# Second attention: all twelve transfers of a quad on SyncE, the keys' low parts on Pool

### Which function is being tuned?

```python
q = hidden_states @ Wq
kv = hidden_states @ Wkv
k, v = jnp.split(kv, 2, axis=-1)
# heads to batch: 2 x 16 sequences of 1024 x 64
scores = jnp.einsum('bid,bjd->bij', q, k) * scale
probs = jax.nn.softmax(scores, axis=2)
out = jnp.einsum('bij,bjd->bid', probs, v)
# batch to heads
return out @ Wo + bo
```

### Which lines change?

SyncE begins all twelve transfers of a quad, on one semaphore per buffer, and Pool begins none. For steps 1 to 15 the keys' low parts are made by Pool as the queries' are, from a copy in float32 that ScalarE makes of the projected piece; the one copy buffer is shared by the four pieces. The first step's pieces stay with VectorE.

```diff
--- before.py
+++ after.py
@@ -692,7 +692,6 @@
     LOAD_AT, SPLIT_AT = 7, 8
 
     AWAY = [(a, c) for a in range(4) for c in range(4) if a != c]
-    BY_SYNC = 8
 
     def unit(self, u):
 
@@ -736,15 +735,15 @@
 
     def low_on_pool(self, s, n):
 
-        return s > 0 and self.KEYS <= n < self.QK
+        return s > 0 and n < self.QK
 
     def copies(self, s, n):
 
-        return QB * (s - 1) + n - self.KEYS + 1
+        return self.QK * (s - 1) + n + 1
 
     def copied_before(self, s, n):
 
-        return (s, n - 1) if n > self.KEYS else (s - 1, self.QK - 1)
+        return (s, n - 1) if n > 0 else (s - 1, self.QK - 1)
 
     def weights_at(self, u, place):
 
@@ -786,7 +785,6 @@
         scores_ready, max_ready, probs_ready = sem("scores_ready"), sem("max_ready"), sem("probs_ready")
         turned_ready, quad_in = sem("turned_ready"), [sem(f"quad_in{i}") for i in range(plan.RING)]
         band_kept = sem("band_kept")
-        quad_in_pool = [sem(f"quad_in_pool{i}") for i in range(plan.RING)]
         values_done, inv_ready, wide_ready = sem("values_done"), sem("inv_ready"), sem("wide_ready")
         spread_ready, spread_taken, attn_ready = sem("spread_ready"), sem("spread_taken"), sem("attn_ready")
         mix_ready, mix_added, x_biased = sem("mix_ready"), sem("mix_added"), sem("x_biased")
@@ -834,7 +832,7 @@
                 sp.wait_ge(turned_ready, QUAD * (m + 1))
                 if m >= plan.RING:
                     sp.wait_ge(values_done, (m - plan.RING) // L1_PER + 1)
-                for a, c in plan.AWAY[:plan.BY_SYNC]:
+                for a, c in plan.AWAY:
                     sp.dma_start(in_place(m, a, c), as_turned(m, a, c)).then_inc(quad_in[m % plan.RING], 16)
 
             for half in range(QB):
@@ -890,8 +888,7 @@
                 s = n // QB
                 if k == 0:
                     for m in (L1_PER * n, L1_PER * n + 1):
-                        pe.wait_ge(quad_in[m % plan.RING], 128 * (m // plan.RING + 1))
-                        pe.wait_ge(quad_in_pool[m % plan.RING], 64 * (m // plan.RING + 1))
+                        pe.wait_ge(quad_in[m % plan.RING], 192 * (m // plan.RING + 1))
                         pe.wait_ge(band_kept, 4 * (m + 1))
                     pe.wait_ge(v_taken, (plan.PIECES - plan.QK) * (s + 1))
                     wait(pe, attn_ready, n)
@@ -965,8 +962,7 @@
                 dve.wait_ge(probs_ready, u + 1)
                 if t == 0 and m >= plan.TURNED:
                     before = m - plan.TURNED
-                    dve.wait_ge(quad_in[before % plan.RING], 128 * (before // plan.RING + 1))
-                    dve.wait_ge(quad_in_pool[before % plan.RING], 64 * (before // plan.RING + 1))
+                    dve.wait_ge(quad_in[before % plan.RING], 192 * (before // plan.RING + 1))
                     dve.wait_ge(band_kept, 4 * (before + 1))
                 nc.vector.transpose(turned[:, m % plan.TURNED, :, :, t, :],
                                     probs[:, u % plan.PROBS, :].rearrange("p (k c i) -> p c k i", c=4, i=32)).then_inc(turned_ready, 1)
@@ -1098,8 +1094,6 @@
                 pool.wait_ge(turned_ready, QUAD * (m + 1))
                 if m >= plan.RING:
                     pool.wait_ge(values_done, (m - plan.RING) // L1_PER + 1)
-                for a, c in plan.AWAY[plan.BY_SYNC:]:
-                    nc.gpsimd.dma_start(in_place(m, a, c), as_turned(m, a, c)).then_inc(quad_in_pool[m % plan.RING], 16)
                 for a in range(4):
                     nc.gpsimd.tensor_copy(in_place(m, a, a), as_turned(m, a, a)).then_inc(band_kept, 1)
                 pool.wait_ge(band_kept, 4 * (m + 1))
```

### What does the profiler show before the change?

How to read it: one execution, slowest core, us unless ns; L and a number is a source line. 1 busy time by engine, 2 the same in 40 slices (tenths; PEclk the granted TensorE clock), 3 DMA queues, 4 the chain that set the end, 5 groups by cost and what they waited for, 6 DMA issues and landing times. The chain is left out here.

```text
span 1431.8 us, 20360 instructions
## 1 busy us (share of the span) xinstructions
PE 1273.7 (89%) x6408; PEld 770.4 (54%) x6408; DVE 1242.2 (87%) x2063; ACT 815.1 (57%) x1354; POOL 609.9 (43%) x729
## 2 busy tenths in 40 slices
PE   5989999987669999999999999999996489999998
PEld 3434444443445455454554554554542468888886
DVE  6878888753698999999999999999994779999998
ACT  2156666663465566666666665666652256666665
POOL 3312222111255677666766667676664011111110
PEclk9989999996789999999999999999998689999999
DMA  6701111000156667766676676677654067667672
GB/s 190 252 17 45 31 31 31 1 2 1 30 149 157 163 160 184 184 168 163 164 180 168 172 179 159 159 188 180 168 151 114 17 154 169 146 156 158 144 160 64
DMA packets 69802, 182.97 MB, mean 128 GB/s; under 512 B 17984, under 2 KB 27840, under 8 KB 65536
## 3 DMA queue, kind: packets, MB, share of 16 engines
q1 hardware_dynamic: 57264, 148.04, 41.5%
q0 software_dynamic: 12288, 33.57, 9.4%
q10 hardware_dynamic: 144, 0.07, 0.0%
HBM read 54.07 MB, written 9.96 MB: 45 GB/s over the span
## 5 line engine op out<-in xcount | busy, mean ns | idle before, releaser
L1059 ACT ACTIVATE a_probs<-a_scores,a_neg_max 128x1024 f32<-128x1024 f32 x256 | 285.1, 1114 | 189.4 <-DVE a_neg_max L960 186.7
L960 DVE TENSOR_REDUCE a_neg_max<-a_scores 128x1 f32<-128x1024 f32 x256 | 307.4, 1201 | 34.4 <-PE a_scores L886 33.5
L971 DVE STREAM_TRANSPOSE a_turned<-a_probs 128x1024 f32<-128x1024 f32 x256 | 315.0, 1230 | 1.7 <-ACT a_probs L1059 0.6
L1104 POOL COPY a_probsT<-a_turned 32x1024 f32<-32x1024 f32 x256 | 264.8, 1034 | 13.6
L899 PE MATMUL a_out_ps<-a_probsT,a_v 128*64 128x512 f32 x1024 | 244.8, 610 | 9.7 <-DMA a_probsT<-a_turned 9.2
L885 PE MATMUL a_scores<-a_k_hi,a_q 128*128 128x512 f32 x512 | 218.1, 426 | 23.4 <-ACT a_probs L1059 19.8
L587 ACT ACTIVATE a_probsT<-a_slots 128x1024 f32<-128x1024 f32 (+1 forms) x192 | 153.2, 810 | 112.3 <-PE a_slots L409 110.9
L886 PE MATMUL a_scores<-a_k_lo,a_q 128*128 128x512 f32 x512 | 203.1, 397 | 0.0
L1102 POOL DMA_DIRECT2D a_probsT<-a_turned x256 | 125.4, 496 | 144.6 <-issue 93.0
L1404 POOL TENSOR_TENSOR moe_w_lo<-moe_w,moe_w_hi 128x384 fp32r<-128x384 f32 x33 | 43.4, 1315 | 269.4 <-ACT moe_w_hi L1370 269.4
L885 PEld LDWEIGHTS a_scores<-a_k_hi,a_q 128*128 128x128 f32 x512 | 97.4, 190 | 92.6 <-issue 41.8
(11 more groups left out here) (196 smaller groups left out, 2275.5 us busy)
## 6 DMA issues: line engine op xcount, KB each, us to landing
a_probsT<-a_turned SPq DMA_DIRECT2D x512, 128.0 KB, 3.5
a_probsT<-a_turned POOLq DMA_DIRECT2D x256, 128.0 KB, 3.4
moe_comb<-comb_dram SPq DMA_DIRECT2D x64, 512.0 KB, 6.5
a_k_hi<-a_k_hi SPq DMA_DIRECT2D x64, 128.0 KB, 2.7
a_k_lo<-a_k_lo SPq DMA_DIRECT2D x64, 128.0 KB, 2.7
moe_w<-moe_w_dram SPq DMA_DIRECT2D x33, 192.0 KB, 4.9
a_q<-stacks_dram SPq DMA_DIRECT2D x32, 128.0 KB, 2.7
a_k<-stacks_dram SPq DMA_DIRECT2D x8, 512.0 KB, 4.1
```

Of the source, the lines that this page charges most:

```text
L960: nc.vector.tensor_reduce(neg_max[:, i:i + 1], scores[:, u % plan.SLOTS, :], axis=AX.X, op=ALU.max, negate=True).then_inc(max_ready, 1)
L971: nc.vector.transpose(turned[:, m % plan.TURNED, :, :, t, :], probs[:, u % plan.PROBS, :].rearrange("p (k c i) -> p c k i", c=4, i=32)).th ...
L1059: nc.scalar.activation(probs[:, u % plan.PROBS, :], scores[:, u % plan.SLOTS, :], ACT.Exp, bias=neg_max[:, j:j + 1], accum_out=sums[:, n % ...
L1104: nc.gpsimd.tensor_copy(in_place(m, a, a), as_turned(m, a, a)).then_inc(band_kept, 1)
```

### How fast was the old version?

| | before |
|---|---|
| median of 3 runs | 1431.18 us |
| the profiled execution's own time | 1433.55 us |
| its span | 1431.8 us |
| busy: PE, DVE, ACT, POOL | 1273.7, 1242.2, 815.1, 609.9 us |
| busy from 600 to 800 us (second attention): PE, DVE, ACT, POOL | 185.95, 191.13, 126.43, 138.10 us |
| granted TensorE clock and DMA share, 600 to 800 us | 1.00, 0.66 |

### What happened to the run time?

Slower: a run takes 3.8% more time than it did.

The changed kernel takes 1485.84 us (median of 4 runs, 1482.39 to 1488.15) against 1429.74 us before (4 runs): a ratio of 1.0377, 95% interval 1.0344 to 1.0410, some 56 us slower. The profiled execution took 1488.15 us, its span is 1486.4 us.

What follows compares the result with a forecast made beforehand. SyncE's in-order key copies and quads bound TensorE's values: 1.3 us plus 3.8 us, less 0.9 us of slack, about 4 us a step; 15 steps give 60 us, so 1490 us, 8 in 10 between 1440 and 1525.

Steps and rivals of the forecast that it cites:

- a wait of about 4 us in each of 15 steps: Second attention: TensorE starts the values reading the last transfer about 4 us later per step, 60 us in all.
- the first low part end 1.3 us later: First key half, second attention: its low part, moved to Pool, ends at 713.3 instead of 711.93, 1.3 us later.
- twelve issues at 0.65 us: SyncE's two quads per step: twelve issues instead of eight, estimated at 0.65 us, take 7.8 us twice, 3.8 us more.
- the landing at 3.5 us: Second quad on SyncE: the last transfer, issued near 728.4 before the change, lands 3.5 us later, near 731.9.
- the 0.9 us of slack: Before the change, last landing near 731.9, TensorE's values at 732.77; 0.9 us taken off the 5.1 us delay.
- 0.74 us an issue: SyncE's quads: at this slower issue time TensorE's values would start 6 us later per step instead of about 4.
- the turned tiles' buffers would come free later: Second attention: buffers of the turned tiles come free later as well; no size given.
- VectorE's saving: Second attention: two subtractions per key half leave VectorE, 2.7 us a step, 40 us in all, but turn into waiting.
- the other side: Rival: transfers land fast enough, VectorE's saving comes through, limited by nearly full TensorE: about 1400 us; faster by over 1%: 0.16.
- VectorE has the most work: Second attention: VectorE was called the engine with the most work; the change takes 2.7 us a step from it.
- Pool's part: Second attention: Pool gets the subtractions at 1275 ns each and loses its four transfers per quad.

### Why was the prediction right, and where a step of it was wrong?

The prediction was 1490 us, slower, by a wait of about 4 us in each of 15 steps. The kernel went from 1429.74 to 1485.84 us. (A quad is four units of 128 queries, whose turned probabilities twelve transfers and four copies put in place; each key half is split into a high part, made by ScalarE, and a low part, made by VectorE before and by Pool after, and SyncE copies both to other partitions.)

**The main cause: SyncE's order.** SyncE begins its transfers in the order in which they are written: four key copies, a quad, four key copies, a quad, and only then can TensorE multiply the first block's values. With twelve issues in a quad instead of eight, and the first key half's low part ending later, the last transfer lands after TensorE wants it. In the profile the time from a key's high part to these values went from 23.86 to 27.78 us, and the step from 43.72 to 47.63 us; TensorE stood for 1.79 us ahead of the values, until the last transfer had landed. Two runs show that this is the cause and not merely a companion. With the same twelve issues, but both quads ahead of the key copies, the kernel took 1429.24 us (1.0005 of before). With the twelve issues and the keys' low parts back on VectorE it took 1466.49 us, and the step was 2.32 us longer than before.

**The terms of the sum.** The prediction had the first low part end 1.3 us later; it was 1.54 (3.36 us after the high part instead of 1.82). It had twelve issues at 0.65 us, so that the issues take 3.8 us longer; they took 0.63 us each in the first quad and 0.70 in the second, and from the first quad's first issue to the second quad's last it was 18.05 us instead of 13.73, 4.3 longer. It left the landing at 3.5 us; this quad's last transfer landed after 2.4 us where it had taken 3.8, so 1.4 were given back. And of the 0.9 us of slack that it took off only 0.5 were used: before, the last landing came 0.7 us ahead of the values, after still 0.2 ahead. So 1.3 + 3.8 - 0.9 makes 4.2, and 1.5 + 4.3 - 1.4 - 0.5 makes the 3.9 measured. The path was right; that the sum came so near is in part luck, since the shorter landing, which the prediction didn't see, made up for terms that were too small and a slack that was too large. (With 0.74 us an issue the same sum gives 6.4 us, where the prediction said 6.)

The Trainium skill, page "DMA: Bandwidth & Descriptors", section "Issuing engines are not separate DMA queues", says that beginning transfers on several engines saves only the time that a sequencer needs to begin them, "which is usually small relative to the DMA itself". In this trace one issue took 0.63 us against a median landing of 2.3 us, but twelve in a row took 7.61 us, and these were on the path. The landing changed as well: its median was 3.5 us before.

**Buffers.** That the turned tiles' buffers would come free later was right: VectorE waited 34.1 us for transfers out of them, in 14 steps, and none of that before.

**What failed: the price of VectorE's saving.** The prediction set the other side at about 1400 us: if TensorE didn't wait for transfers, VectorE's 2.7 us a step would come through, limited by TensorE. When TensorE didn't wait, in the run with the quads ahead of the key copies, the time was 1429.24 us, nothing below before. In that run VectorE waited 51.5 us for scores instead of 28.3 and 12.9 us for exponentials, and from the high part to the values it took 23.87 us, as before. TensorE was busy for 185.44 of 200 us, as before (185.95). Above all, VectorE had made both low parts of a step in a stretch of 13.04 us in which TensorE, with values, projections and scores, was busy without a gap. In the run with the quads first TensorE was again busy for all of these 13.04 us and VectorE for 11.07 instead of 12.89, and the step took 43.72 us, as before: there TensorE sets the pace, and VectorE's saving turned into waiting. Putting the low parts back on VectorE in that order cost 11 us (1.0079 against 1.0005), not 40. So the statement that VectorE has the most work was true of the stage's sum and told little of these units.

**What the forecast didn't see: Pool's own order.** It took Pool's part as a delay of 1.3 us against 0.9 us of slack. With the keys' low parts on Pool and its four transfers left to it, the kernel took 1459.57 us against 1428.30 of the kernel before beside it, 31 us more: Pool, in order, has its transfers and copies between the two key halves, SyncE waits for it 28 times instead of 14, and ScalarE for the one copy buffer. In one of its steps SyncE's second key copies start 13.94 us after the high part instead of 11.77, and the values 1.79 us later than before. Against the same 1428.30 us twelve transfers on SyncE alone cost 38 us (1466.49); both halves together cost 56, less than the sum of the two.

### What carries over to other kernels?

An engine that only begins transfers has a timeline like any other: write down what it begins between a result and the transfers that its consumer waits for, at the measured time of an issue, and see who stands at the end. Where two kinds of transfer share such a queue, look at their order before their count: here those needed at once, put ahead of those needed a step later, took 1485.84 back to 1429.24 us with the count unchanged. And a saving on the busiest engine is read from the units in which it falls, not from the stage's sum.

### What did the runs show of the hardware?

The landing of SyncE's quad transfers goes with how many Pool begins beside them: a median of 3.5 us with eight and four before (3.6 with the keys' low parts on Pool), 3.0 us with ten and two, and 2.3 us in all four kernels with twelve on SyncE, whatever the order. The page after:

```profile
a_probsT<-a_turned SPq DMA_DIRECT2D x768, 128.0 KB, 2.3
```

TensorE's waits show in the granted clock as well. Two neighbouring stretches of the changed kernel:

```profile
750.00:755.00 5.00, 4.12 (x24) 3.10 (x24) 2.65 (x4) 2.65 (x5) 4.65 (x5) 1.00 0.82 187
755.00:760.00 5.00, 3.36 (x14) 2.87 (x12) 5.00 (x8) 3.41 (x6) 2.03 (x2) 0.68 0.87 200
```

The first has the full clock, 2.4 GHz, with short gaps of TensorE; in the second TensorE stood for 1.64 us before 756.87, waiting for VectorE's `attnT`, and the mean is 0.68, so about two thirds of it were at 1.2 GHz. Eight small matmuls in it took longer than the same eight later in the step:

```profile
756.87 2.05 PE L919 MATMUL a_side<-l_wo_sb,a_attnT 128*128 128x128 f32 x8 [1.64 <-DVE a_attnT L992]
...
778.08 1.16 PE L919 MATMUL a_side<-l_wo_sb,a_attnT 128*128 128x128 f32 x8
```

This wasn't on the path, since the values behind it waited for their transfers until 763.89. In the run with the quads first the stretch from 600 to 800 us has a clock of 1.00, as before, against 0.97 in the changed kernel.
